# Five stage boundaries of a four-layer attention kernel merged, and one layer's keys made a stage earlier

### What is the reference?

```python
# layer 0: twice  x += cross_attention(layer_norm(x), ctx)   (16 heads of 128), then
x = x + gelu(layer_norm(x) @ w_fc1 + b_fc1) @ w_fc2 + b_fc2
# layers 1 and 3 (16 heads of 16; keys and values from ctx and x, 512 of them):
o   = attention(x @ q_w, concat(ctx, x) @ kv_w, mask) @ out_w + out_b + x
out = gelu(rmsnorm(o) * postnorm_w @ mlp_w1 + mlp_b1) @ mlp_w2 + mlp_b2 + x
# layer 2 (32 query heads of 8, 8 key/value heads, keys and values from ctx only):
o   = attention(x @ Wq + bq, ctx @ Wk + bk, ctx @ Wv + bv, mask) @ Wo + bo + x
out = (o - mean(o)) * rsqrt(var(o) + EPS) * gamma + beta
```

### Which lines change?

1. `project_and_mlp` replaces `project_out`, `rms_turn` and `mlp` of layers 1 and 3 with one stage. The moments of a tile are taken right behind its sum, each half of the tokens gets its own deviation, and the second half is turned by PE behind the second hidden tile. The copies of the turned output go half to DVE, half to ACT.
2. `norm_and_mlp` (layer 0) does `layer_norm` and `mlp` in one stage; the low parts of `w1` are made in four quarters, and PE waits for each as it comes to it.
3. `project_and_scale` does layer 2's `project_out` and `final_norm` in one stage, by halves, with ACT normalising.
4. `out_w` and the bias row are loaded during the attention; the row is added to x by POOL there.
5. `WideKeys`: layer 2's keys are made, split and stored in layer 1's `project_and_mlp`. Layer 2 loads them at once; turning x is part of `wide_projections`; only the first of four groups of queries is stored and loaded ahead of the attention, the others inside it. The mask is loaded by batches.

```diff
-def project_out(core, name, c, o_all, wo, bo, dst, next_layer=None):
-def final_norm(core, name, gamma, beta):
-def turn(core, name, src, xT):
-def rms_turn(core, name, src, ahead, eps, scale):
-def mlp(core, name, w, b1, w2, b2, gelu, next_layer=None, out=None):
+def project_and_mlp(core, c, o_all, weights, dst, scale, w1, b1, w2, b2, gelu, wide=None, y=None):
+            @block.gpsimd
+            def _(pool):
+                core.clear_used(pool)
+                for half in range(2):
+                    for quarter in range(2 * half, 2 * half + 2):
+                        w.split_low(pool, z, quarter)
+                    deviation(core, pool, half, z, half)
+                if keys:
+                    for half in range(2):
+                        keys.low(pool, half)
+                for q in range(4):
+                    mlp.w2_low(pool, q)
+            @block.tensor
+            def _(pe):
...
+                out.turn(pe)
+                for t in range(TT):
+                    out.product(pe, t)
+                if keys:
+                    pe.wait_ge(z.y_out, 5)
+                    keys.keys(pe, 0)
+                turn(0)
+                if keys:
+                    pe.wait_ge(z.y_out, 6)
+                    keys.keys(pe, 1)
+                for n in range(2 * FT):
+                    if n < 4:
+                        pe.wait_ge(z.y_out, n + 5)
+                    if keys and n < 2:
+                        pe.wait_ge(keys.f_done, n + 1)
+                    mlp.hidden(pe, n)
+                    if n == 1:
+                        turn(1)
+                for t in range(TT):
+                    mlp.outputs(pe, t)
+            @block.vector
...
+                for half in range(2):
+                    for t in range(half * HT, (half + 1) * HT):
+                        out.add(dve, t)
+                        out.observe(dve, t)
+                    variance_and_square(half)
+                for n in range(2):
+                    low(n)
+                for n in range(2 * FT):
+                    if keys and n == FT:
+                        dve.wait_ge(wide.k_stored, 6 * 16)
+                    mlp.hidden_high(dve, n)
...
 def wide_projections: sync
-                sp.dma_start(mask[:], ins["mask_Bx1xSxS2_ff0"]...)
-                stores(1)
-                stores(3)
-                sp.wait_ge(k_stored, 16 * 3)
-                load_keys(c, sp, k_stack, k_st, 0, first_in)
-                stores(5)
-                sp.wait_ge(q_stored[0], 16 * 3)
-                load_queries(c, sp, q_stack, q_st, 0, slice(0, c.NQ // 2), first_in)
-                sp.wait_ge(mask_in, 16)
-                sp.wait_ge(q_stored[1], 16 * 3)
-                sp.wait_ge(first_in, 16 * 8)
+                sp.wait_ge(front.k_stored, 6 * 16)
+                load_keys(c, sp, front.k_stack, k_st, 0, z.first_in)
+                load_mask(core, sp, mask, 0, z.mask_in)
+                weights.load_row(sp, z.row_in)
+                for part in range(2):
+                    sp.wait_ge((z.q_hi, z.q_lo)[part], 1)
+                    q_late.store(front, sp, 0, (high(0), low(0)), part, z.q_stored)
+                sp.wait_ge(z.q_stored, 3 * 16)
+                load_queries(c, sp, front.q_stack, q_st, 0, slice(0, c.NQ // 2), z.first_in)
+                sp.wait_ge(z.mask_in, 16)
+                sp.wait_ge(z.first_in, 16 * 8)
 wide_attention: sync
+                store(1)
+                load_mask(core, sp, mask, 1, batch_in[1])
+                sp.wait_ge(q_stored[0], 3 * 16)
+                load_queries(c, sp, front.q_stack, q_st, 0, slice(NQ // 2, NQ), batch_in[0])
...
+                weights.load(sp, z.out_in)
+                sp.wait_ge(z.out_in, 16 + core.load_projections(sp, 3, z.out_in))
```

More of the change, by code:

```diff
@@ L254, in flat_after, with second_half @@
         dve.wait_ge(self.z.tile_turned, n + 1)
-        self.nc.vector.tensor_scalar(self.flat[:, kt, cols], self.turned[:, n, :], self.sc[:, kt:kt + 1],
+        self.nc.vector.tensor_scalar(self.flat[:, n], self.turned[:, n, :], self.sc[:, kt:kt + 1],
                                      self.sc[:, KT + kt:KT + kt + 1], ALU.mult, ALU.add).then_inc(self.z.flat_late, 1)
+    def second_half(self, dve, beside):
+        core, z = self.core, self.z
+        self.shift(dve, 0, 0)
+        for t in range(2, 4):
+            self.normalise_vector(dve, t)
+        self.constants(dve)
+        for t in range(4, TT):
+            observe(core, dve, core.x, t, z)
+        variance(core, dve, 1, z, 0)
+        beside()
+        self.low(dve, 0, early=1)
+        self.shift(dve, 1, 1)
+        for t in range(6, TT):
+            self.normalise_vector(dve, t)
+        self.flat_after(dve, 1, high=2)
+        self.low(dve, 1, late=1)
+        self.flat_after(dve, 3)
+        self.flat_after(dve, 2, high=3)
+        self.low(dve, 2, late=3)
+        self.low(dve, 3, late=2)
     def low(self, dve, n, early=0, late=0):
@@ L460, in _ @@
             def _(sp):
-                if queries:
-                    ahead.load_qk(sp, 1, z.second_qk)
-                    ahead.load_v(sp, 1, z.second_v)
+                ahead.load_qk(sp, 1, z.second_qk)
+                ahead.load_v(sp, 1, z.second_v)
                 ahead.prepare_sync(sp, z)
@@ L474, in _ @@
                     norm.normalise_scalar(act, t)
[L475 to L479, removed]
+                act.wait_ge(z.second_qk, 32)
+                ahead.split_high(act, ahead.second_parts()[0], z.second_hi)
                 norm.high(act, 2)
                 norm.high(act, 3, flat=2)
[L482 to L488, removed]
+                act.wait_ge(z.second_v, 16)
+                ahead.split_high(act, ahead.second_parts()[1], z.second_hi)
+                for g in range(2):
+                    queries.high(act, g)
             @block.gpsimd
@@ L493, in _ @@
                 core.clear_used(pool)
[L494 to L500, removed]
+                ahead.first_key_bias(pool, z)
+                for n, part in enumerate(ahead.second_parts()):
+                    pool.wait_ge(z.second_hi, n + 1)
+                    ahead.split_low(pool, part, z.second_lo)
             @block.vector
             def _(dve):
[L504 to L525, removed]
+                norm.second_half(dve, lambda: ahead.head_columns(dve, z))
+                for g in range(2):
+                    queries.low(dve, g)
             @block.tensor
@@ new lines, in _, with __init__, cols, ps @@
+                for g in range(2):
+                    queries.products(pe, g)
+class WideFront:
+    KW = 64
+    def __init__(self, st, core):
+        self.core, self.nc, self.c = core, core.nc, Small(2)
+        self.q_stack = core.nc.dram_tensor("q_stack2", (self.c.NQ, 4, 3, self.c.HD, T), F32).ap()
+        self.k_stack = core.nc.dram_tensor("k_stack2", (self.c.NQ, 3, self.c.HD, T), F32).ap()
+        self.k_stored = st.sem("k_stored")
+class WideKeys:
+    def __init__(self, st, front, banks, whole, room):
+        self.front, self.core, self.nc, self.banks = front, front.core, front.nc, banks
+        KW = front.KW
+        self.f, self.hi, self.lo = whole, room[0][0:KW], room[1][0:KW]
+        self.k_done, self.f_done, self.hi_done, self.lo_done = [
+            st.sem(n) for n in ("k_done", "k_f_done", "k_hi_done", "k_lo_done")]
+        self.bias = columns(self.core, "L2_xattn_bk")[0:KW, 0:1]
+    def cols(self, half):
+        return slice(half * 512, (half + 1) * 512)
+    def ps(self, half):
+        return self.banks[0:self.front.KW, half]
+    def keys(self, pe, half):
+        KW, core = self.front.KW, self.core
+        for kt in range(KT):
+            mm = self.nc.tensor.matmul(self.ps(half), core.wkv[:, kt, 0:KW], core.cT[:, kt, self.cols(half)],
+                                       start=(kt == 0), stop=(kt == KT - 1))
+        mm.then_inc(self.k_done, 1)
+    def high(self, act, half):
+        act.wait_ge(self.f_done, half + 1)
+        self.nc.scalar.activation(self.hi[:, half], self.f[:, half], ACT.Copy).then_inc(self.hi_done, 1)
+    def add_bias(self, act, half):
+        act.wait_ge(self.k_done, half + 1)
+        self.nc.scalar.activation(self.f[:, half], self.ps(half), ACT.Identity, bias=self.bias).then_inc(self.f_done, 1)
+    def low(self, pool, half):
+        pool.wait_ge(self.hi_done, half + 1)
+        self.nc.gpsimd.tensor_tensor(self.lo[:, half], self.f[:, half], self.hi[:, half].bitcast(F32), ALU.subtract
+                                     ).then_inc(self.lo_done, 1)
+    def store(self, sp):
+        for part, (kept, slots) in enumerate(((self.hi, (0, 2)), (self.lo, (1,)))):
+            sp.wait_ge((self.hi_done, self.lo_done)[part], 2)
+            for half in range(2):
+                for n in slots:
+                    sp.dma_start(self.front.k_stack[:, n, :, self.cols(half)], kept[:, half].bitcast(F32)
+                                 ).then_inc(self.front.k_stored, 16)
@@ new lines, in norm_and_mlp, with _ @@
```

(194 more changed lines are left out.)

675 lines of the change are left out of this document (299 added, 376 removed).

### What does the profiler show before the change?

One profiled execution on the slowest core, in us unless ns is written; L12 is line 12 of the kernel. 1 busy time (PEld: TensorE's weight loads), 2 busy tenths in 40 slices (PEclk: granted clock), 3 DMA queues, 4 the chain that ended last, 5 costly groups with the idle time before them and its releaser, 6 DMA issues. The chain is left out here.

```text
span 1360.8 us, 27452 instructions
## 1 busy us (share of the span) xinstructions
PE 1222.3 (90%) x9144; PEld 1008.0 (74%) x9144; DVE 984.0 (72%) x2228; ACT 724.9 (53%) x1644; POOL 491.9 (36%) x638
## 2 busy tenths in 40 slices
PE   5999999999799999998699699869599977699969
PEld 5999999998699999997598355558377756455558
DVE  5778888778788788887564588474488865689464
ACT  5666566566666567666532277341166632177441
POOL 4744554453654454442240000030199940000030
PEclk9999999999899999999799599879799997699889
DMA  5111001100311110100305873020760013874020
GB/s 177 47 32 33 22 17 31 31 24 0 106 32 32 32 31 23 31 15 0 98 1 107 106 83 40 13 79 2 210 124 2 2 52 74 126 80 57 13 66 32
DMA packets 55406, 70.90 MB, mean 52 GB/s; under 512 B 6696, under 2 KB 47404, under 8 KB 52976
## 3 DMA queue, kind: packets, MB, share of 16 engines
q1 hardware_dynamic: 53704, 65.83, 23.3%
q10 hardware_dynamic: 1600, 3.76, 1.0%
HBM read 46.79 MB, written 8.13 MB: 40 GB/s over the span
## 5 line engine op out<-in xcount | busy, mean ns | idle before, releaser
L993 ACT ACTIVATE a_prob<-a_s_ps,a_negmax 128x257 f32<-128x257 f32 x256 | 119.0, 476 | 93.6 <-DVE a_negmax L1075 93.6
L2085 DVE TENSOR_REDUCE s_mx<-s_s_ps 128x2 f32<-128x1024 f32 x128 | 151.9, 1211 | 18.3 <-PE s_s_ps L2130 18.0
L2070 ACT ACTIVATE s_probT<-s_st_ps 128x512 f32<-128x512 f32 x256 | 132.2, 606 | 56.3 <-PE s_st_ps L2144 54.0
L934 POOL TENSOR_TENSOR x_v_hi<-a_v_sum,x_one 128x512 fp32r<-128x512 f32 x60 | 63.2, 1053 | 244.5 <-DVE a_v_sum L1064 244.4
L1874 POOL TENSOR_SCALAR s_below<-s_masked,s_mx 128x256 f32<-128x256 f32 x256 | 117.8, 480 | 28.8 <-DVE s_mx L1902 28.0
L605 POOL TENSOR_TENSOR rstd<-base,power 128x4 f32<-128x4 f32 x4 | 4.0, 1009 | 334.4 <-DVE base L622 334.4
L1090 DVE TENSOR_TENSOR a_pT_lo<-a_t_ps,a_pT_hi 128x512 fp32r<-128x512 f32 x128 | 88.2, 689 | 37.3 <-ACT a_pT_hi L1006 35.6
L1075 DVE TENSOR_REDUCE a_negmax<-a_s_ps 128x2 f32<-128x514 f32 x128 | 87.0, 688 | 23.8 <-PE a_s_ps L1136 23.7
L1902 DVE CUSTOM_DVE_ANT_0 s_masked<-s_s_ps,l_mask 128x256 f32<-128x256 f32 x256 | 90.7, 421 | 15.7 <-PE s_s_ps L1939 15.7
L1006 ACT ACTIVATE a_pT_hi<-a_t_ps 128x512 fp32r<-128x512 f32 x128 | 76.6, 599 | 46.8 <-PE a_t_ps L1190 43.2
L1134 PE MATMUL a_s_ps<-x_k_hi,x_q_hi 128*128 128x258 f32 x256 | 74.7, 292 | 11.2 <-ACT a_prob L993 5.4
(11 more groups left out here) (293 smaller groups left out, 4047.2 us busy)
## 6 DMA issues: line engine op xcount, KB each, us to landing
a_wo_raw<-L_xattn_wo SPq DMA_DIRECT2D x16, 256.0 KB, 3.4
x_wqk_raw<-L_xattn_wq SPq DMA_DIRECT2D x31, 128.0 KB, 2.3
x_wqk_raw<-L_xattn_wk SPq DMA_DIRECT2D x31, 128.0 KB, 2.3
x_wv_raw<-L_xattn_wv SPq DMA_DIRECT2D x15, 256.0 KB, 3.2
l_k_st<-k_second SPq DMA_DIRECT2D x12, 256.0 KB, 9.3
l_k_st<-k_stack SPq DMA_DIRECT2D x16, 192.0 KB
l_q_st<-q_stack SPq DMA_DIRECT2D x12, 192.0 KB
x_vbias<-L_xattn_bias_v SPq DMA_DIRECT2D x2, 1024.0 KB, 7.1
```

Of the source, the lines that this page charges most:

```text
L993: nc.scalar.activation(prob[:, n % 2, qt, 0:NK], s_ps[:, n % 2, qt, 0:NK], ACT.Exp, bias=negmax[:, n % 2, qt:qt + 1], accum_out=den[:, n % ...
L2070: nc.scalar.activation(probT[:, third % 2, n // 4, n // 2 % 2, n % 2], st_ps[:, u % 3], ACT.Exp, scale=c.scale).then_inc(z.exp_done, 1)
L2085: nc.vector.tensor_reduce(mx[:, i % 2, qt, a::2], s_ps[:, n % 2], AX.X, ALU.max).then_inc(z.max_done, 1)
```

### How long did it take before?

| | us |
|---|---|
| median of 3 runs | 1364.05 (1360.95 to 1368.05) |
| the profiled execution | 1362.59, its span 1360.8 |
| PE busy | 1222.3 (90%) |
| DVE busy | 984.0 (72%) |
| ACT busy | 724.9 (53%) |
| POOL busy | 491.9 (36%) |
| granted TensorE clock, mean | 0.939 of full speed |

### What was expected?

PE was taken to bound the kernel at 90% busy, idle at the seams; gains of 8 + 11 + 15 + 10 + 5 = 49 us lead from 1364 to 1315 us, with 1302 to 1331 in 8 of 10 cases.

### Did it help?

The edit saved 4.0% of the run time.

The changed kernel takes 1308.91 us (median of 4 runs, 1307.81 to 1309.75) against 1363.16 us before (median of 4, one run more than in the table of the page before): the ratio is 0.9597, 95% interval 0.9569 to 0.9625. The profiled execution has a span of 1307.9 us, 52.9 less than before.

What follows compares the result with a forecast made beforehand.

Steps and rivals of the forecast that it cites:

- Layer 1's tail: From turning the attention's output to the first hidden tile, 25.5 us: tile starts about 15 us in, about 8 us gained.
- the second turning: In layer 1's MLP stage, PE's transposing of the second half comes later than the first hidden tile and takes 2 us.
- Layer 3's tail: Behind layer 3's attention: a 9.5 us wait, called the same as layer 1's, and no keys to make; about 11 us gained.
- Layer 2's front: Turning x to first scores, 31.6 us: scores come about 16 us after the turning, 15 us gained.
- The later queries: Layer 2's query groups after the first have 16 us and more of attention to land in.
- Layer 2's tail: Up to the next turning, 27.2 us becomes 17 by halves and with ACT's help: 10 us gained.
- Layer 0: The wait of 5.57 us behind layer 0's norm goes nearly whole: 5 us gained.
- the strongest way to slower: Denser tails keep all three MLPs' 96 hidden matmuls each at 1.2 GHz: some 58 us cost, ending at 1373 us.
- moments behind each sum and normalising by halves: In layer 1's tail, these let the first hidden tile start about 15 us after the start.
- only 0.75 MB of queries stored ahead: In layer 2's front, this with keys stored earlier brings first scores about 16 us after turning x: 15 us gained.
- A few us may be lost to new waits: Merged stages put more on POOL and ACT in order, low parts ahead of the deviation, costing perhaps a few us.

### Why was the prediction right, and where its steps were off?

The main cause of the 54 us is idle time of PE at the seams between stages, taken out by starting each next piece of work as soon as its first operands are there. PE's idle time fell from 138.5 to 95.0 us with the same 9144 matmuls. The prediction said that PE bounds the kernel, that the change removes almost no work of PE and that the gain is idle time, seam by seam. That holds for 43.5 us of the 52.9 us between the two traces; the other 9.4 us are busy time of PE, for which it had no term. The total, 1315 us with a range of 1302 to 1331, was 6 us above the measured 1309.

Seam by seam, in us of the traces (together 55.1; outside the seams the kernel became 2.2 longer):

- Layer 1's tail: "about 8" forecast. From the attention's end to the first hidden tile of the MLP it went from 25.5 to 13.9, with the MLP behind it from 74.2 to 62.0: 12.1. This term was mis-sized most. The prediction put the first tile at 15 and took the second turning (PE transposing the second half of the tokens, now inside the MLP) as 2 us. The tile came at 13.9 and the turning takes 1.04 at a granted clock of 1.00; and the MLP itself, at 1.00 in place of 0.94, became 0.4 shorter though the turning went into it.
- Layer 3's tail: "about 11", argued from a wait of 9.5 us that it called the same as layer 1's, which was 8.50. The first tile comes 12.2 earlier, the MLP behind it is 2.5 longer (second turning 1.0, the rest a lower clock): 9.7. With the same code of this layer it was 8.9 to 11.4 in five traces.
- Layer 2's front: "15 us gained", first scores 16 us after the turning of x. It went from 31.6 to 16.2: 15.5. The later queries, loaded inside the attention, did land in time, as forecast: that attention took 126.5 us, 125.8 before.
- Layer 2's tail: "10". It went from 27.2 to 16.4: 10.8.
- Layer 0: "5". It went from 60.4 to 53.4: 7.0. With PE made to wait for all operands ahead of its first hidden tile, but no stage boundary, the stretch was 60.6 again. So this overlap is the whole cause there: some 5.5 us are the wait, which was the forecast, and 1.4 us the clock of the MLP, which it left out.

Two steps behind these sums were off. First, the sum had no term for the clock, and the strongest way to slower that it named, denser tails that keep the three MLPs at 1.2 GHz, didn't come about. The granted clock of the MLPs went from 0.94 of full speed to 0.97 in layer 0, from 0.94 to 1.00 in layer 1 and from 1.00 to 0.97 in layer 3. Over the seams PE's busy time fell by 9.1 us with the same matmuls. That less idle time is behind it is shown for layer 0: with the wait put back, PE's busy time there was 51.0 us in place of 48.9, at a clock of 0.52 and 0.95 (tail and MLP) in place of 0.65 and 0.97. The Trainium skill, "TensorE: Matmul & The Clock Gate", Part 1, says that throttling is the default and that activity releases it. Layer 1's tail agrees: PE was busy for 13.3 of 25.5 us at 0.78 before and for 13.7 of 13.9, the keys' products among them, at 1.00 after. Layer 3's MLP doesn't follow from it: it went from 1.00 to 0.97 behind a denser tail.

Second, for the tails of layers 1 and 3 the prediction gave moments behind each sum and normalising by halves as the reason, and the halves are the smaller part. With the stages merged but nothing by halves (the kernel took 1313.4 us), these tails and MLPs gave back 5.6 of 21.9 us. A stage boundary put back as well ahead of the first hidden tile (1316.9 us) delayed it by 1.8 and 2.0 us; two were removed per tail, so some 4 us of each tail's 12 are boundaries, an estimate, and the prediction had no term for them. The output weights being there ahead of the stage give 1.0 us more in layer 1 (2.83 us from turning to product before, 1.85 after). What is left came without the halves too; that it is the statistics, run behind each sum in place of one run at the end, is likely but not shown. So it is in part luck that these two terms came near.

In layer 2's tail, with all eight sums made ahead of the deviations again, 1.9 of the 10.8 us came back. The weights are 2.1 us (3.97 us from turning to product before, 1.84 after). The rest is read from the trace alone: before, DVE ran the moments (2.7 us) and the normalising (2.7 us) behind the last sum; now the moments stand behind each sum and ACT normalises. No run separates these from the boundary that went there.

For layer 2's front the prediction gave two reasons, keys stored earlier and only 0.75 MB of queries stored ahead. Each is needed: all queries and the mask ahead make the front 7.8 us longer, keys made in layer 2 again 9.2. The second moves 3.16 MB in the front and the first 5.52, so the volume isn't the measure. In both the last store ahead of the reload started 12.6 us after the turning and not 6.4. With all queries ahead that is the time it takes to make three more groups, 2.05 us each. With the keys made there, the first queries are ready 3.7 us later, as PE makes the keys first, and their store then stands 1.8 us behind the six stores of the keys in SP's queue. The Trainium skill, "DMA: Bandwidth & Descriptors", Anatomy of one DMA — SWDGE (gpsimd) path, says that any semaphore wait happens on the issuing sequencer, ahead of dispatch. The trace agrees: SP, the issuing engine, stood for 6.1 us until the keys' high parts were made and issued nothing in that time.

"A few us may be lost to new waits" didn't come true to that size: the keys cost layer 1 1.8 us (62.0 against 60.2 without them), for 9.2 gained in the front.

### What carries over to other kernels?

At a seam, list what the first piece of the next stage truly needs, and let its engine wait for that alone: here making PE wait for all operands in front of one MLP cost 7 us. Removing a boundary, moving weights and statistics ahead and splitting in halves are separate gains, and the halves gave less than half of each tail's gain: 5.6 us of 21.9 in two tails with their MLPs, 1.9 of 10.8 in another. Where operands pass through DRAM, look at when the last store of the chain is issued, when its data were ready, and what stands ahead of it in that queue, before counting bytes.

### What did the runs show of the hardware that was not expected?

The clock of an MLP varies in a way that these runs don't explain. Layer 3's MLP took 48.1 us at a granted clock of 1.00 before the change, 50.6 at 0.97 after it, and 51.5 at 0.95 in another execution of the changed kernel. Two kernels with the same code in this layer, changed only in layer 2 or earlier, had 49.0 us at 0.99 and 1.00. So it differs between executions, by up to 2.5 us. Without halves it took 49.9 at 0.96, and with a boundary ahead of it, which puts 2 us of idle time there, 48.1 at 1.00; layer 1's MLP went the other way in the same two kernels, 47.5 at 0.96 with the boundary and 45.9 at 1.00 without:

```profile
883.85:929.72 45.87, 45.09 (x289) 41.11 (x289) 29.05 (x50) 15.66 (x24) 8.63 (x6) 1.00 0.06 18
...
1261.76:1311.70 49.94, 46.89 (x288) 42.41 (x288) 26.99 (x50) 15.03 (x22) 6.19 (x4) 0.96 0.07 22
```

```profile
885.79:933.25 47.46, 46.68 (x288) 42.29 (x289) 27.10 (x48) 15.12 (x23) 9.46 (x6) 0.96 0.05 18
1267.48:1315.60 48.12, 45.07 (x288) 41.09 (x288) 25.67 (x48) 14.17 (x21) 6.19 (x4) 1.00 0.07 23
```

(The columns are stretch, length, busy time and instructions of PE, PEld, DVE, ACT and POOL, granted clock, share of the DMA engines, GB/s; the first fence is the kernel without halves, the second the one with the boundary.) The boundary cost 3.8 us at the two seams, while one MLP was 1.8 us shorter and the other 1.6 longer. With one trace each, and 2.5 us between executions of the same code, these two aren't shown to come from the boundary. What decides the clock that an MLP meets stays open.
